# Copies out of a shared accumulator bank move from ScalarE to VectorE, and masks directly behind the scores

**Trace summary.** How to read it: one execution, slowest core, us unless ns; L and a number is a source line. 1 busy time by engine, 2 the same in 40 slices (tenths; PEclk the granted TensorE clock), 3 DMA queues, 4 the chain that set the end, 5 groups by cost and what they waited for, 6 DMA issues and landing times. The chain is left out here.

```text
span 1023.4 us, 19462 instructions
## 1 busy us (share of the span) xinstructions
PE 880.1 (86%) x5848; PEld 707.4 (69%) x5848; DVE 629.9 (62%) x1843; ACT 518.4 (51%) x1650; POOL 376.7 (37%) x710
## 2 busy tenths in 40 slices
PE   3683507989899999999999999999869999999996
PEld 1353406978867777777777777777648888888885
DVE  7797684435456676776666667665466655546533
ACT  2335102333477776777767677777633243332431
POOL 5105156011165666667665665654520000000000
PEclk9895557998999999999999999999879999999999
DMA  9100016665510000000000000000000000000000
GB/s 316 62 1 0 0 36 194 177 180 148 155 47 6 7 6 2 6 5 5 5 5 5 3 3 5 5 1 1 1 1 1 11 1 11 11 10 10 1 11 20
DMA packets 39713, 37.79 MB, mean 37 GB/s; under 512 B 4993, under 2 KB 31457, under 8 KB 39265
## 3 DMA queue, kind: packets, MB, share of 16 engines
q1 hardware_dynamic: 37600, 32.81, 10.7%
q0 software_dynamic: 2048, 4.20, 1.4%
HBM read 26.77 MB, written 10.22 MB: 36 GB/s over the span
## 5 line engine op out<-in xcount | busy, mean ns | idle before, releaser
L780 POOL TENSOR_SCALAR pb<-pb,rec 128x128 f32<-128x128 f32 (+1 forms) x512 | 218.6, 446 | 193.5 <-DVE rec L963 193.4
L1046 ACT ACTIVATE pb<-ps_s,neg 128x128 f32<-128x128 f32 (+1 forms) x512 | 208.8, 450 | 6.7 <-DVE neg L956 6.7
L956 DVE TENSOR_REDUCE neg<-ps_s 128x4 f32<-128x1024 f32 (+1 forms) x96 | 113.2, 1220 | 96.1 <-PE ps_s L1204 74.3
L1192 PE MATMUL ps_s<-kt,qt 64*128 64x128 f32 (+1 forms) x1024 | 107.2, 341 | 21.4 <-ACT pb L1046 19.9
L1046 ACT ACTIVATION_READ_ACCUMULATOR pb<-ps_s,neg 128x1 f32 x512 | 122.0, 238 | 0.0
L1192 PEld LDWEIGHTS ps_s<-kt,qt 64*128 64x128 f32 x1024 | 77.6, 186 | 59.2 <-issue 47.5
L1222 PE MATMUL ps_t<-ident,pb 128*128 128x128 f32 x768 | 104.2, 279 | 4.4 <-ACT ot L1065 2.3
L1222 PEld LDWEIGHTS ps_t<-ident,pb 128*128 128x128 f32 x768 | 85.8, 143 | 22.6 <-issue 10.8
L1397 POOL TENSOR_TENSOR rs_out<-ve_out,neg_half 128x4 f32<-128x4 f32 x8 | 8.1, 1006 | 224.8 <-DVE ve_out L1466 224.8
L1053 ACT ACTIVATE pt<-ps_t 128x1024 f32<-128x1024 f32 x48 | 49.2, 1024 | 81.8 <-PE ps_t L1222 81.8
L968 DVE COPY pt<-ps_t 128x1024 f32<-128x1024 f32 x48 | 58.5, 1218 | 17.0 <-PE ps_t L1222 17.0
(11 more groups left out here) (271 smaller groups left out, 1917.2 us busy)
## 6 DMA issues: line engine op xcount, KB each, us to landing
w1b<-in SPq DMA_DIRECT2D x46, 256.0 KB, 3.0
sorted_x<-zero SPq DMA_DIRECT2D x1, 2944.0 KB, 13.1
xin<-sorted_x SPq DMA_DIRECT2D x46, 64.0 KB, 2.6
sorted_y<-res SPq DMA_DIRECT2D x46, 64.0 KB, 2.7
xs<-in SPq DMA_DIRECT2D x4, 512.0 KB, 5.8
w<-in SPq DMA_DIRECT2D x1, 2048.0 KB, 18.2
w<-in SPq DMA_DIRECT2D x2, 1024.0 KB, 8.1
out<-xs SPq DMA_DIRECT2D x8, 256.0 KB, 2.3
```

Source lines behind the costliest of these rows:

```text
L780: last = pool.tensor_scalar(v, v, rec[u % 2][:, j:j + 1], 1.0, ALU.mult, ALU.mult)
L956: dve.reduce_max(neg[u % 2][:, 0:heads], banks_of(u).rearrange("p (e k) -> p e k", e=heads), AX.X, negate=True).then_inc(q["max_ready"], 1)
L1046: last = act.activation(pb[u % 2][:, c], s[:, c], ACT.Exp, bias=neg[u % 2][:, j:j + 1], accum_out=tot[u % 2][:, j:j + 1])
L1192: pe.matmul(s[:, par * 512 + j * size:par * 512 + (j + 1) * size], qt[slot][m, p * W + rows:p * W + rows + P], kt[slot][m, 0:size], start= ...
```

**Timings so far.**

| what | before |
|---|---|
| time, median of 3 runs (lowest to highest) | 1024.77 us (1023.94 to 1026.46) |
| the profiled execution: time, and its span | 1025.15 us, 1023.4 us |
| busy over the span: TensorE, VectorE, ScalarE, GpSimd | 86%, 62%, 51%, 37% |
| 500 to 600 us, in the attention: TensorE, VectorE, ScalarE, GpSimd | 94.86, 68.60, 74.22, 64.36 us |
| granted TensorE clock from 500 to 600 us, share of full | 1.00 |

**Computes.**

```python
def _L1_attn_ref(x, w_q, w_kv, w_out, ln_g, ln_b, lno_g, lno_b):
    xn = _layernorm(x, ln_g, ln_b)
    q = jnp.einsum('bnc,ec->bne', xn, w_q)
    kv = jnp.einsum('bnc,ec->bne', xn, w_kv)
    k, v = jnp.split(kv, 2, axis=-1)
    ...
    sim = jnp.einsum('bhid,bjd->bhij', q, k)
    sim = jnp.where(causal_mask, max_neg, sim)
    attn = jax.nn.softmax(sim.astype(jnp.float32), axis=-1).astype(sim.dtype)
    out = jnp.einsum('bhij,bjd->bhid', attn, v)
    ...
    out = jnp.einsum('bne,ce->bnc', out, w_out)
    return _layernorm(out, lno_g, lno_b)

x = x + _layernorm(_L0_ffn_ref(...))
x = x + _layernorm(_L1_attn_ref(_layernorm(x, axis=-1), ...), axis=-1)
```

**Modification.** VectorE gets `take_z`, `take_keys`, `take_queries` and `take_projection` for all batches but the first, whose four copies stay with ScalarE. In each window one stands behind the two `largest` and one behind `copy_turned`, both ahead of the window's `invert` calls. On TensorE both `mask` calls of a window come ahead of the first `turn` instead of behind it.

```diff
 @block.vector
+                    def take_projection(b, slot, h):
+                        dve.wait_ge(q["proj_made"], b * 2 + (2 - h))
+                        c = W if h == 1 else D
+                        dve.tensor_copy(ob[slot][:, h * D:(h + 1) * D], ring[:, c:c + D]).then_inc(q["proj_read"], 1)
+
+                    def take_z(n, slot):
+                        dve.wait_ge(q["ring_made"], n * BLOCKS + 1)
+                        if later(n, 2):
+                            take_projection(n - 2, slot, 1)
+                        dve.tensor_scalar(xf[:], ring[:, 0:W], lng[:, 0:1], lnb[:, 0:1], ALU.mult, ALU.add).then_inc(q["ring_read"], 1)
+
+                    def take_keys(n, slot):
+                        dve.wait_ge(q["ring_made"], n * BLOCKS + 2)
+                        if later(n, 2):
+                            take_projection(n - 2, slot, 0)
+                        dve.tensor_copy(kt[slot][:], ring[:, W:2 * W])
+                        dve.tensor_copy(vv[slot][:], ring[:, 0:HALVES * DH]).then_inc(q["ring_read"], 1)
+
+                    def take_queries(n, slot, c):
+                        dve.wait_ge(q["ring_made"], n * BLOCKS + (3 + c))
+                        dve.tensor_scalar(qt[slot][:, c * 512:(c + 1) * 512], ring[:], SCALE * SCALE, None, ALU.mult).then_inc(q["ring_read"], 1)
...
                     def attend(b, slot):
+                        other, prep = 1 - slot, within(b, 1)
                         for w in range(WINDOWS):
                             following = pair(b, w + 1) if exists(b, w + 1) else []
                             for nb, nu in following:
                                 largest(nb, nu)
+                            if prep and w == 0:
+                                take_z(b + 1, other)
+                            elif prep:
+                                take_queries(b + 1, other, 2 * w - 2)
+                            elif w == 0:
+                                take_projection(b - 1, other, 1)
                             copy_turned(b, 2 * w + 1)
+                            if prep and w == 0:
+                                take_keys(b + 1, other)
+                            elif prep:
+                                take_queries(b + 1, other, 2 * w - 1)
+                            elif w == 0:
+                                take_projection(b - 1, other, 0)
                             if w == 0 and within(b, 2):
                                 feed_first(b + 2, slot)
...
 @block.scalar
                         copy_turned(b, 2 * w)
-                        if prep:
-                            if w == 0:
-                                take_z(b + 1, other)
...
-                        following = pair(b, w + 1) if exists(b, w + 1) else []
-                        for nb, nu in following[0:1]:
-                            exponent(nb, nu)
-                        if prep:
-                            if w == 0:
-                                take_keys(b + 1, other)
...
-                        for nb, nu in following[1:2]:
-                            exponent(nb, nu)
+                        if exists(b, w + 1):
+                            for nb, nu in pair(b, w + 1):
+                                exponent(nb, nu)
...
 @block.tensor
                             scores(nb, slot if w + 1 < WINDOWS else other, nu)
-                        turn(b, 2 * w)
                         for nb, nu in following:
                             mask(nu)
+                        turn(b, 2 * w)
```

More of the change, by code:

```diff
@@ L978, in attend @@
                             if w == 1 and later(b, 1):
-                                tail_first(dve, b - 1, 1 - slot)
+                                tail_first(dve, b - 1, other)
                             for nb, nu in following[0:1]:
@@ L988, in attend @@
                             if w == 2 and later(b, 1):
-                                tail_second(dve, b - 1, 1 - slot)
+                                tail_second(dve, b - 1, other)
                             for nb, nu in following[1:2]:
@@ L1011, in _ @@
                     sequences(attend)(dve)
+                    take_projection(B - 1, 1, 1)
+                    take_projection(B - 1, 1, 0)
                     tail_third(dve, B - 2, 0)
@@ L1015, in _, with take_z @@
                 def _(act):
[L1016 to L1023, removed]
+                    def take_z(n):
+                        act.wait_ge(q["ring_made"], n * BLOCKS + 1)
                         act.activation(xf[:], ring[:, 0:W], ACT.Identity, scale=lng[:, 0:1], bias=lnb[:, 0:1]).then_inc(q["ring_read"], 1)
                     def take_keys(n, slot):
-                        act.wait_ge(q["ring_made"], copied(n, 2))
-                        if later(n, 2):
-                            take_projection(n - 2, slot, 0)
+                        act.wait_ge(q["ring_made"], n * BLOCKS + 2)
                         act.activation(kt[slot][:], ring[:, W:2 * W], ACT.Copy)
@@ L1033, in take_queries @@
                     def take_queries(n, slot, c):
-                        act.wait_ge(q["ring_made"], copied(n, 3 + c))
+                        act.wait_ge(q["ring_made"], n * BLOCKS + (3 + c))
                         act.activation(qt[slot][:, c * 512:(c + 1) * 512], ring[:], ACT.Copy, scale=SCALE * SCALE).then_inc(q["ring_read"], 1)
@@ L1065, in take_out @@
                                 act.activation(ot[:, c:c + (512 if u in FIRST else 256)], bank_out(u), ACT.Copy).then_inc(q["o_read"], 1)
[L1067 to L1072, removed]
                     def window(b, slot, w):
-                        other, prep = 1 - slot, within(b, 1)
                         if w > 0:
@@ L1134, in _ @@
                     along((0, turn_tile), (1, relu_even), hooks={
-                        33: [lambda: take_z(0, 0)],
+                        33: [lambda: take_z(0)],
                         35: [lambda: take_keys(0, 0)],
@@ L1145, in _ @@
                     take_out(B - 1, 2)
-                    take_projection(B - 1, 1, 1)
-                    take_projection(B - 1, 1, 0)
                 @block.tensor
```

**Forecast.** A loop of turn, VectorE's copy and reciprocal, GpSimd's weighing and next odd turn was taken to bound the kernel; 0.4 + 0.8 = 1.2 us per batch over some 13 batches, about 15 us, gave 1039 us, range 1021 to 1053.

**Outcome.** The edit cost 1.5% of the run time.

The changed kernel takes 1040.62 us (median of 4 runs, 1039.26 to 1041.89) against 1025.51 us before beside it (1023.94 to 1026.46): ratio 1.0149, 95% interval 1.0129 to 1.0168. It is 15 us slower.

What follows compares the result with a forecast made beforehand.

Steps and rivals of the forecast that it cites:

- This loop already closes last: Attention stage: VectorE's copy, other work and reciprocal, GpSimd's weighing, next odd turn set TensorE's order; weighing ends 565.04, turn 565.28.
- 0.4 us a batch: Last window of a batch: VectorE's copy of about 0.6 us moves invert and weighing back, about 0.4 net.
- the first reciprocal waits for the keys and moves back by 1.9 us: First window: take_keys waits for keys made at 579.08, feed_first follows; first reciprocal moves from 578.97 to about 580.9.
- a slack of 1.1 comes off, so 0.8 is lost: First window: both weighings ended 1.1 us ahead of the turn at 555.90, so 1.9 less 1.1 is lost.
- The relief of the exponents: TensorE's wait on the exponents, 1.1 us about once per batch, goes, but inside the same span as its relief.
- Earlier maxima and exponents gain nothing: Attention stage: starting maxima and exponents earlier brings no time while VectorE's queue releases GpSimd.
- 512 columns were to take VectorE about 0.6 us: VectorE's new copies, ahead of the reciprocals: 512 columns take about 0.6 us, from 1.22 for 1024.

**Why the prediction was right, and which steps were not.**

The prediction was 1039 us, slower by 1.2 us a batch; measured were 1040.62 us and 1.12 us a batch. In each window TensorE turns the weights of two units, first the even one and then the odd one. Each turn needs GpSimd's weighing of that unit, and each weighing a reciprocal out of VectorE's queue. The main cause of the outcome is where the copies stand in VectorE's queue: ahead of the reciprocals that release GpSimd's weighing, on which TensorE's turns wait (29.0 us after, 0.2 before, from 330 to 790 us). With the same copies on VectorE, but the second one of each window behind the first reciprocal, the kernel took 1.0040 of the time before (1.0024 to 1.0056); as changed, 1.0149. With feed_second, a normalisation of the layer beside, moved behind the second reciprocal as well, it took 1.0001 (0.9987 to 1.0015). As feed_second stood ahead of that reciprocal before the change too, this last step shows the loss made up for, and not that the copies' place made its last 0.4%.

The Trainium skill, "PSUM — Partial Sum Buffer", section "Engine vs sequencer instructions", says that the queues of ScalarE, VectorE and GpSimd are strictly first in, first out. The trace agrees: VectorE stands idle 1.80 us for the keys at 558.09, and its reciprocal behind them begins only at 559.80, though ScalarE's last sum of that unit was read by 556.00.

Point by point:

- "This loop already closes last", on the second weighing of the last window: nearly. Before, that weighing ended 0.24 us ahead of the odd turn, and TensorE was not idle in front of this turn (0.2 us of waits on GpSimd in the whole attention); the prediction took no such slack off. After the change the turn waits 1.24 us. The loss there was put at 0.4 us a batch; the stretch from the middle to the last odd turn grew by 0.21, since TensorE's wait of 1.12 us on the exponents inside the same stretch went.
- In the first window the first reciprocal waits for the keys and moves back by 1.9 us: right to the digit. GpSimd's start behind the odd turn went from 4.33 to 6.22 us, 1.89 more.
- Of these 1.9 us a slack of 1.1 comes off, so 0.8 is lost: the term that was mis-sized. The stretch from the first to the middle odd turn grew by 1.22 us. The slack was read at the second of the two weighings, which the odd turn needs. The even turn needs only the first, the first eight of the twelve instructions, and before the change it began 0.43 us behind their end:

```profile
552.60 0.37 POOL L780 TENSOR_SCALAR pb<-pb,rec 128x128 f32<-128x128 f32 x1
...
553.40 1.09 PE L1222 MATMUL ps_t<-ident,pb 128*128 128x128 f32 x8
```

1.89 less 0.43 is 1.46; with the copies alone on VectorE the stretch grew by 1.54 (10.41 to 11.95). With the masks ahead of it the even turn comes later anyway and waits 0.72 us for GpSimd; the odd turn's 0.25 us for ScalarE's copy belong to the masks' move. With the second copy behind the first reciprocal the stretch was 10.71, so the copies ahead of that reciprocal make 0.92 of the 1.22.
- The relief of the exponents lies inside the same span and doesn't come off again: right from the middle to the last window (the 1.12 us above), wrong behind it. From the last window's odd turn to the next first one the stretch shrank by 0.38 us; there the scores of the next batch took 2.42 us before, with ScalarE's exponents ending inside them at 570.21, and 2.03 after. In the batch read here the three errors, -0.19, +0.42 and -0.38, nearly cancel; the close hit is in part luck.
- Earlier maxima and exponents gain nothing while VectorE's queue releases GpSimd: wrong. This judged the masks' move as worth nothing, and it is worth nothing alone (1.001). But the copies alone cost 1.0309, and with the masks ahead 1.0149: the move gives back half of the loss. It lets the maxima begin while the even turn still waits for GpSimd; with the masks behind that turn VectorE idled 2.32 us for them.
- 512 columns were to take VectorE about 0.6 us, by its 1.22 for 1024: measured 0.68. The tile views, of before and after (x count: min, median, max ns):

```profile
L1035 ACT ACTIVATE qt<-ring x40: 597/608/621, 408.5 to 685.7; 128x512 f32<-128x512 f32 x40
```

```profile
L972 DVE TENSOR_SCALAR qt<-ring x40: 673/680/692, 412.3 to 699.9; 128x512 f32<-128x512 f32 x40
```

The copies are 12% slower on VectorE, 0.07 us each. That is 0.3 us for the four of a batch, while the runs with the same copies elsewhere in the queue lost 0.4% and nothing, so the speed of the copy isn't the cause. The Trainium skill, "VectorE: DVE Perf Modes", section on the TRN2 errata, gives 120 + columns cycles at 0.96 GHz for VectorE and 172 + columns at 1.2 GHz for ScalarE from PSUM, where the ring lies, to SBUF, the columns divided by a speed-up factor that is taken as 1 here: by estimate 0.66 and 0.57 us. The traces agree within 7%.

What stays open: how far below the time before the kernel could go with VectorE making all copies. With feed_second behind the second reciprocal too, TensorE still waited 22.1 us in the attention (18.6 before), and no order without these waits was tried. Nor was feed_second moved in the kernel before, so what the copies cost at the best order of VectorE's queue is not known.

**What to carry to other kernels.**

Before work is moved to an engine with idle time, look at what stands behind it in that engine's queue: a copy that waits for its producer holds up every small instruction behind it, here a 0.2 us reciprocal on which GpSimd's weighing and then TensorE's turn waited. Put the releasing instruction ahead of the copy, and work that nobody waits for behind both; then look again at what stands behind that work, for feed_second in its new place made TensorE wait 8.9 us for copies of queries. And judge two parts of a change together: the masks' move was worth nothing alone and half of the loss beside the copies.

**What the runs showed of the hardware that was not expected.**

VectorE and GpSimd slowed each other a little, but only beside some instructions. A weighing of 128x128 took 0.37 us and eight in a row 2.80, in the last window of the changed kernel, beside VectorE's maxima and a copy of queries. Beside VectorE's scaling of ob and its sum into xs, both within SBUF, single weighings took 0.50 and 0.59 us (at 560.21 and 560.69 in the changed kernel). Beside its copies of keys and values out of the ring they kept 0.38 us (552.84 to 553.92 with the second copy behind the first reciprocal). VectorE's pair of scalings of yb took 0.57 us in the changed kernel, where a weighing began 0.30 us into it, and 0.76 us with the second copy behind the first reciprocal, where the weighing covers it. The mechanism was not tested.
